# Ten identity products taken out between the last attention pairs and the router of a one-core transformer block

**Profiler page.** The page is one execution under the profiler, slowest core; times in us unless marked ns, Lnnn a source line. Parts: engine busy times, 40 slices in busy tenths (PEclk is TensorE's granted clock), DMA queues, the critical chain, the costliest instruction groups (busy, mean ns, idle before and its releaser), DMA issues.

```text
span 170.2 us, 3344 instructions
## 1 busy us (share of the span) xinstructions
PE 158.2 (93%) x1320; PEld 139.9 (82%) x1320; DVE 77.3 (45%) x278; ACT 62.3 (37%) x171; POOL 10.6 (6%) x23
## 2 busy tenths in 40 slices
PE   6799999899978989999799999999999999999970
PEld 4688877687867777789689999999998899999940
DVE  0038788966979788876740111101035320202250
ACT  1102473465553445057147233333413125150030
POOL 3143111000000000120300000000000000000000
PEclk9999999999999999999999999999999999999998
DMA  5999999500000000000000558393924000000012
GB/s 153 405 381 428 429 422 420 248 4 0 6 0 4 0 4 2 0 0 4 0 0 0 200 166 377 98 399 83 410 64 187 0 0 0 4 0 0 0 60 90
DMA packets 5551, 21.47 MB, mean 126 GB/s; under 512 B 960, under 2 KB 2208, under 8 KB 3488
## 3 DMA queue, kind: packets, MB, share of 16 engines
q1 hardware_dynamic: 4672, 20.02, 30.3%
q10 hardware_dynamic: 864, 1.25, 2.3%
HBM read 20.64 MB, written 0.62 MB: 125 GB/s over the span
## 4 chain that ended last, share of the span: by engine, by line
PE 79%; DVE 12%; DMA 2%; ACT 2%; issue 2%
PE bank L837 79%; DVE pr L515 2%; DMA wls<-wl_dram 2%; DVE mx L508 2%; DVE stat L443 1%; DVE ys L538 1%; DVE km L502 1%; ACT pr L327 1%; DVE h L437 1%; DVE mv L448 0%; DVE rs L532 0%; DVE ve L453 0%; ACT pT L311 0%; ACT kf L303 0%; DVE lall L657 0%
## 5 line engine op out<-in xcount | busy, mean ns | idle before, releaser
L403 ACT ACTIVATE km<-bank,b1s 128x160 f32<-128x160 f32 (+2 forms) x72 | 26.9, 379 | 42.5 <-PE bank L837 38.3
L837 PE MATMUL bank<-tokT,w1s 128*128 128x160 f32 (+2 forms) x288 | 40.4, 294 | 0.0
L837 PEld LDWEIGHTS bank<-tokT,w1s 128*128 128x128 f32 x288 | 38.3, 190 | 0.2
L837 PE MATMUL bank<-km,w2s 128*128 128x160 f32 x256 | 36.1, 300 | 0.0
L837 PEld LDWEIGHTS bank<-km,w2s 128*128 128x128 f32 x256 | 35.1, 190 | 0.5 <-issue 0.4
L805 DVE TENSOR_SCALAR xps<-bank,b2s 128x150 f32<-128x150 f32 x16 | 6.0, 373 | 56.7 <-PE bank L837 56.7
L837 PE MATMUL bank<-wls,xps 128*114 128x256 f32 (+1 forms) x72 | 18.1, 410 | 1.0 <-DMA wls<-wl_dram 1.0
L837 PEld LDWEIGHTS bank<-wls,xps 128*114 128x114 f32 (+1 forms) x72 | 12.9, 185 | 5.5 <-DMA xps<-xp_dram 1.7
L327 ACT ACTIVATE pr<-pr 128x608 f32<-128x608 f32 x8 | 5.7, 710 | 10.9 <-DVE pr L515 10.9
L272 ACT ACTIVATE lnv<-ve 114x1 f32<-114x1 f32 (+1 forms) x12 | 2.4, 202 | 18.1 <-DVE ve L453 18.0
L837 PE MATMUL bank<-bds,shared 128*114 128x128 f32 x64 | 8.9, 282 | 0.0
(11 more groups left out here) (92 smaller groups left out, 182.2 us busy)
## 6 DMA issues: line engine op xcount, KB each, us to landing
w1s<-w_dram SPq DMA_DIRECT2D x8, 1024.0 KB, 8.1
w2s<-w_dram SPq DMA_DIRECT2D x8, 1024.0 KB, 8.0
xps<-xp_dram SPq DMA_DIRECT2D x4, 342.0 KB, 7.7
wls<-wl_dram SPq DMA_DIRECT2D x3, 256.0 KB, 4.7
out_dram<-hb SPq DMA_DIRECT2D x5, 114.0 KB
xps<-xp_dram ACTq DMA_DIRECT2D x1, 342.0 KB, 4.1
const<-consts_dram ACTq DMA_DIRECT2D x1, 303.5 KB, 6.4
wus<-wu_dram SPq DMA_DIRECT2D x1, 256.0 KB, 8.1
```

The costliest lines, as they stand in the source:

```text
L403: nc.scalar.activation(gT[:, e % 2, c, a:b], bank[F1_BANK[i % 4]][:, 0:b - a], ACT.Gelu, bias=b1s[:, e * NH + c:e * NH + c + 1]).then_inc( ...
L837: return nc.tensor.matmul(out_, lhsT, rhs, start=start, stop=stop, **kw)
```

**Old kernel.**

| | before |
|---|---|
| median time, us | 171.76 |
| span of the profiled execution, us | 170.2 |
| TensorE products, share of the span | 93% |
| VectorE / ScalarE, share of the span | 45% / 37% |
| TensorE on the chain that ended last | 79% |
| mean granted TensorE clock | 0.997 |
| TensorE busy, 64 to 70 us | 5.82 of 6.00 us, granted clock 1.00 |
| TensorE busy, 80 to 84 us | 3.09 of 4.00 us, granted clock 1.00 |
| TensorE busy, 164 to 166 us | 0.78 of 2.00 us, granted clock 1.00 |
| TensorE busy, 166 to 169 us | none, granted clock 1.00 |

**Computes.**

```python
h = _L0_tok_ref(x, W_lin, b_lin, class_token, position_embeddings)
h = concatenate([cls_tok, h], axis=1)                 # 16 x 38 x 256
h = h + attn(layernorm(h), Wq, Wk, Wv, Wu, bu)        # 16 heads, causal
h = h + ffn(layernorm(h), router_w, w1, b1, w2, b2)
...
# ffn, per picture: each of 8 experts takes its best 10 of 38 tokens
scores = softmax(x @ router_w.T)
gate_vals, sel_idx = top_k(scores.T, 10)
y = gelu(tokens @ w1 + b1) @ w2 + b2                  # 256 -> 1024 -> 256
out = scatter_add(sel_idx, y * gate_vals)
```

**Modification.** The helper `keep_warm` and its four calls are taken out of TensorE's program, with 2, 4, 2 and 2 products. No result of theirs was read.

```diff
-            def keep_warm(n, free):
-                for _ in range(n):
-                    mm(bank[free][:, 0:128], ident, ident)
...
             transpose_y(6)
-            keep_warm(2, S_BANK[0])
             spread_router(0)
 
             weigh_values(7)
-            keep_warm(4, P_BANK[1])
             transpose_y(7)
-            keep_warm(2, P_BANK[1])
             attention_out(4)
             slots_back(0)
             attention_out(5)
...
             gather(1)
-            keep_warm(2, P_BANK[1])
             transpose_rows(4, 1)
             gather(2)
```

**After the run.** Slower: a run takes 0.71% more time than it did.

The kernel takes 173.51 us (median of 14 runs, 172.33 to 174.67), the kernel before in the same comparison 172.17 us (171.17 to 173.01). The ratio is 1.0071, with a 95% interval of 1.0046 to 1.0096: slower by 0.5 to 1.0%. The range that was forecast ended at 173.4 us.

The account below looks back on a forecast made before the run. TensorE was taken as the limit in the expert layers; 0.1 plus 0.1 to 0.35 us freed, or 0.2 to 0.4 us off 171.76 us, gave 171.5 us, range 170.8 to 173.4.

Parts of the forecast that it names:

- the clock: Whole kernel: full speed was expected to stay without fillers, as idle pieces near 66 to 70 us are about 1 us or shorter.
- The fillers hide waits: TensorE, 66 to 69 us: taking out the first two and next four identity products moves nothing; real products wait for VectorE.
- What comes free: Fillers at 69.03 and 74.09 us: of nearly 3 us of filler, 0.2 to 0.4 us comes through to the expert layers.
- its terms, 0.1 and 0.1 to 0.35: About 0.1 us free from the two fillers at 69.03 us, 0.1 to 0.35 from the last two at 74.09 us.
- the other side: Near 66 to 70 us: close idle pieces taken for idleness, about 4 us at half clock, costing about 2 us: 173.8 us.
- the slower side: Whole kernel: the outcome slower by over 1%, chance 0.19.
- The rival: Experiments' theory, no chance given: real products behind removed fillers start later behind an emptied queue, costing time at any clock.

**Why the prediction was wrong.**

The step that failed is the clock: the kernel after was taken to run at full speed, and the fall of the clock is the main cause of its loss.

- **The fillers hide waits: right.** The forecast was that the first six of the ten products free nothing, since the real products behind them wait for VectorE. They start on VectorE's release in the kernel after too, now after 0.48 and 1.09 us in which TensorE is shown idle.
- **What comes free: too large.** 0.2 to 0.4 us were to reach the experts (its terms, 0.1 and 0.1 to 0.35, add up to 0.45). The two products ahead of the output product freed nothing (it starts 0.14 us after the outputs are ready in both kernels: 69.67 against 69.53 us, 69.18 against 69.04 us). With the last two products alone taken out, the first expert product came 0.08 us earlier. In the kernel after their place gives back 0.40 us, where TensorE comes late after the first fall of the clock (1.08 us behind ahead of that place, 0.68 at the experts).
- **The clock: this step failed.** The forecast took each idle piece by itself, "about 1 us or shorter, which the kernel has elsewhere at full clock", and saw that they come close together, but gave the fall of the clock only as the other side, at 173.8 us, above the end of its own range, and with the chance of the slower side, 0.19. The main cause of the measured 1.0071 is that fall. In the profiled execution the granted clock went to half from 69.6 to 73.1 us, which cost 1.57 us against the kernel before, and again from 83.3 to 86.7 us, which cost 1.47 us. The mean clock was 0.986 or less in 11 of 14 executions; of 52 executions of the kernel before, none was under 0.989. The two executions without a fall amid the work by their mean, 0.999, took 172.33 and 172.59 us, where the kernel before at 0.999 took 172.15 to 172.46.
- **Its size: near.** The other side was priced at about 2 us, for one stretch of 4 us. The profiled execution had two stretches, of 3.5 and 3.4 us, and lost 3.04 us in them (1.57 + 1.47), of which 0.40 came back. The medians differ by 1.34 us: eight of 14 executions have means of 0.983 to 0.986, which fit one fall and not two (two of 3.4 us alone would make 0.980); their traces were not taken.
- **Why looking at single gaps misled.** With only the four products out, the same 1.09 us wait is open, and the kernel took 171.78 us (ratio 0.9975, 0.9955 to 0.9996) at full clock in the stretches where the kernel after loses it. With only these four kept it took 172.39 us (1.0012, 0.9983 to 1.0040), again at full clock there. That is read from one trace of each; of their 24 executions none had a mean under 0.990. Between 64 and 69.6 us TensorE was busy 4.33 and 4.56 us in these two, and 3.44 us with all ten out. Either part of the fillers was enough; only with the three waits of 0.48, 1.09 and 0.48 us all open did the clock fall. The last two fillers have no part in the first fall, as they stand behind it, at 74 us. The Trainium skill ("TensorE: Matmul & The Clock Gate", section "A second HAM failure mode: psum-queue depth-cycling") tells of another kernel, which goes round the PSUM banks in each iteration, where TensorE idles so often for a short while between groups of products that its clock goes down and up. This trace agrees as to short idle pieces, with 1.09 us as the longest in the waits ahead of the fall at 69.6 us; what opened them here were waits for VectorE and ScalarE.
- **The rival.** If starting behind an emptied queue had cost the time, the kernel with the 1.09 us wait open would have been slower, and it was not. Nor would three products more, put into the wait at 82 us of the kernel after, have left it at 172.55 us (1.0038, 1.0006 to 1.0069, where the rival asked for 173.5 us or more); its trace shows the first fall and not the second.

What stays open: the wait of about 0.9 us ahead of the second fall is in the kernel before as well, and in the kernels with four or six of the fillers, and their traces keep full clock behind it. It was followed by a fall only in the trace that had fallen already. Whether the second fall needs the first wasn't tried, nor whether the first would come with the 1.09 us wait and only one of the two of 0.48 us open. Nor was an execution of the kernel before with a mean clock near 0.990 (18 of 52) caught in a trace. Those took 172.57 us in the median, the other 34 171.79; where they lose it, and whether their clock fell amid the work or only at the end, is not known. The same holds for eight of the 12 executions with only the four kept.

**What to carry to other kernels.**

Filler that ends before the real product behind it is released costs nothing on the path, so taking it out has nothing to give; first compare the two times. Then judge the clock over the whole run of lulls that a change opens, not gap by gap, and read the granted clock by stretch in the kernel after. A smaller set of fillers may do: here four of the ten kept the clock in their trace, and so did the other six.

**What was not expected of the hardware.**

The clock fell behind a stretch in which TensorE was still busy 3.44 of 5.60 us and never idle for more than 1.09 us, and it stayed at half for over 3 us although TensorE was then busy all the time. A stretch at half clock cost 1.57 and 1.47 us here, a little less than half of its length (3.5 and 3.4 us); why less was not tested. Executions of one and the same program differ in it: the kernel without any of the ten ran at a mean clock from 0.969 to 0.999, and its fastest execution, 172.33 us, lies inside the spread of the kernel before.
